# Routed tiles of two sizes, the first shared chunk inside the last attention steps, and the last routing links between rectifications

**Profiler page.** How to read it: one execution, slowest core, us unless ns; L and a number is a source line. 1 busy time by engine, 2 the same in 40 slices (tenths; PEclk the granted TensorE clock), 3 DMA queues, 4 the chain that set the end, 5 groups by cost and what they waited for, 6 DMA issues and landing times.

```text
span 895.0 us, 22261 instructions
## 1 busy us (share of the span) xinstructions
PE 838.8 (94%) x7696; PEld 572.5 (64%) x7696; DVE 720.3 (80%) x1786; ACT 574.5 (64%) x1164; POOL 500.3 (56%) x615
## 2 busy tenths in 40 slices
PE   2779999999999999999999889999999999999995
PEld 1334544455544555455444668999999999999985
DVE  6768999999999999999995477777777777777672
ACT  2148888888888888888878533554554455455441
POOL 6211434426666776667577564055555555555497
PEclk9999999999999999999999999999999999999998
DMA  6565555555555556556431035254554555553396
GB/s 185 136 136 136 109 136 126 122 127 136 150 135 131 134 137 152 133 125 158 116 97 44 26 120 165 52 169 147 157 172 151 153 164 160 151 160 109 97 278 217
DMA packets 108356, 123.28 MB, mean 138 GB/s; under 512 B 13462, under 2 KB 81174, under 8 KB 108246
## 3 DMA queue, kind: packets, MB, share of 16 engines
q1 hardware_dynamic: 99158, 102.70, 44.0%
q0 software_dynamic: 9088, 19.15, 6.3%
HBM read 69.91 MB, written 51.00 MB: 135 GB/s over the span
## 4 chain that ended last, share of the span: by engine, by line
PE 76%; DVE 8%; POOL 6%; issue 5%; DMA 2%; SPq 1%; ACT 1%; POOLq 0%; DVEq 0%; ACTq 0%
PE ps_o L742 13%; PE ps_s L708 12%; PE ps_s L868 11%; PE ps_st L884 6%; PE ps_o L884 6%; PE ps_turn L884 5%; PE ps_st L868 3%; DVE neg_max L1133 3%; PE ps_st L731 3%; POOL row_place L656 2%; PE ps_shared L697 2%; PE ps_shared L850 2%; PE ps_turn L688 2%; PE ps_turn L684 2%; PE ps_turn L754 2%
## 5 line engine op out<-in xcount | busy, mean ns | idle before, releaser
L1133 DVE TENSOR_REDUCE neg_max<-ps_s 128x2 f32<-128x512 f32 x512 | 337.0, 679 | 29.1 <-PE ps_s L708 24.7
L944 ACT ACTIVATE prob_place<-ps_st 128x512 f32<-128x512 f32 x512 | 292.5, 602 | 49.3 <-PE ps_st L731 44.5
L647 POOL DMA_INDIRECT pair_rows<-y,mark_row x156 | 149.7, 960 | 141.3 <-DVE mark_row L1320 77.1
L708 PE MATMUL ps_s<-k_place,place 48*128 48x256 bf16 x1024 | 183.2, 283 | 23.3 <-DMA k_place<-k_parts 9.0
L731 PE MATMUL ps_st<-place,k_place 51*128 51x256 bf16 x1024 | 179.0, 276 | 1.9 <-ACT prob_place L944 1.4
L1012 ACT ACTIVATE k_place<-prob_place 128x512 f32<-128x512 f32 x148 | 93.2, 631 | 124.6 <-DVE prob_place L1303 116.3
L708 PEld LDWEIGHTS ps_s<-k_place,place 48*128 48x128 bf16 x1024 | 66.5, 95 | 126.8 <-issue 60.9
L575 POOL DMA_INDIRECT slot_rows<-row_place,choice_row x128 | 125.8, 983 | 38.6 <-issue 35.5
L742 PE MATMUL ps_o<-prob_place,v_aug 128*32 128x256 f32 x2048 | 145.1, 391 | 0.0
L1303 DVE TENSOR_SCALAR prob_place<-ps_s 128x512 f32<-128x512 f32 x165 | 113.7, 691 | 10.5 <-PE ps_s L868 5.8
L868 PE MATMUL ps_s<-xT_parts,fc_parts 128*128 128x512 f32 x351 | 90.7, 402 | 0.0
(11 more groups left out here) (166 smaller groups left out, 1423.6 us busy)
## 6 DMA issues: line engine op xcount, KB each, us to landing
k_parts<-qk_place SPq DMA_DIRECT2D x96, 128.0 KB
place<-q_parts SPq DMA_DIRECT2D x64, 192.0 KB, 4.1
k_place<-k_parts SPq DMA_DIRECT2D x64, 192.0 KB, 4.5
place<-slot_rows SPq DMA_DIRECT2D x39, 272.0 KB, 3.2
place<-in_w_fc SPq DMA_DIRECT2D x39, 256.0 KB, 3.2
place<-in_w_proj SPq DMA_DIRECT2D x39, 256.0 KB, 2.6
row_place<-pair_rows SPq DMA_DIRECT2D x32, 256.0 KB, 3.2
q_parts<-qk_place SPq DMA_DIRECT2D x32, 192.0 KB
```

The source lines that it names most:

```text
L647: pool.indirect_dma_start(out=pair_rows, out_offset=bass.IndirectOffsetOnAxis(mark_row[:, j % V, q:q + 1], 0), in_=y[:, j % V, q, :], in_o ...
L708: done = pe.matmul(ps_s[S_BANK[h]][:, q, :], q_stack[part, b % U, h // 2, q * P:(q + 1) * P], k_stack[part, b % U, h // 2, :], start=True, ...
L944: act.activation(probs[:, other(h) % 8, :, :], ps_st[h % 2][:, :, :], ACT.Exp, scale=SCALE).then_inc(exp_done, 1)
L1133: dve.tensor_reduce(neg_max[:, b % 2, :, h], ps_s[S_BANK[h]][:, :, :], AX.X, ALU.max, negate=True).then_inc(max_done, 1)
```

**Timings so far.**

- time, median of three runs (lowest, highest): 899.13 us (898.36, 899.94)
- profiled execution: its time, its span: 896.91 us, 895.0 us
- TensorE matmul busy: 838.8 us, 94%
- VectorE busy: 720.3 us, 80%
- ScalarE busy: 574.5 us, 64%
- GpSimd busy: 500.3 us, 56%
- mean granted TensorE clock: 0.991

**Task.**

```python
x = x + attention(layernorm(x), wq, wk, wv, wo, bo)
flat = layernorm(x).reshape(T, D)                      # T = 8192, D = 128
probs = softmax(flat @ router_w.T)
topk_p, topk_i = top_k(probs, 2)
topk_w = topk_p / maximum(topk_p.sum(-1, keepdims=True), 1e-9)
combine = zeros((T, 8)).at[arange(T)[:, None], topk_i].add(topk_w)
for e in range(8):                                     # d_ff = 512
    out = out + square(relu(flat @ w_fc[e].T)) @ w_proj[e].T * combine[:, e:e + 1]
out = out + square(relu(flat @ shared_fc.T)) @ shared_proj.T
x = x + out
```

**Change tried.** Routed work is now 40 tiles: 32 of 512 rows and 8 of 256, every fifth tile a small one, with a table of two kinds of entries computed with fewer dependent operations. The 8 closing fills of unused rows are halved. Up- and down-projection are cut into pieces. The four up pieces of chunk 0 stand in step 32 and its four down pieces in step 33, with VectorE doing its rectification and squaring. After the steps TensorE begins with two up pieces of chunk 1 and the transposition of the last heads, ahead of the wait for normalised rows. The last group's links stand between rectifications of chunks 2 and 3, and the table is finished after the rectification of chunk 6 instead of chunk 5.

```diff
-    TILES = (TOP_K * T - E) // TILE + E
-    MOST = T // TILE
+
+
+    HALF_TILE = TILE // 2
+    BIG, SMALL = TOP_K * T // TILE, E
+    TILES = BIG + SMALL
+    MOST = T // HALF_TILE
+    PAD = 4
...
+    def small(j):
+        return j % 5 == 4
+
+    def entry_of(j):
+        return BIG + j // 5 if small(j) else j - j // 5
+
+    def blocks(b):
+        return Q // 2 if routed(b) is not None and small(routed(b)) else Q
+
+    def blocks_added(n, j):
+        return sum(blocks(tile_of(i)) for i in range(n, j, V))
...
+        def ps_h(b, f):
+            return (s_bank[f % 2] if b == 0 else [s_bank[0], s_bank[1], s_bank[2], st_bank[0]][f])[:, :]
+
+        def ps_y(b):
+            return (s_bank[2] if b == 0 else [st_bank[1], ps_turn, ps_o][b % V])[:, :].rearrange("p (q d) -> p q d", d=D)
...
+        LAST_SLOT = {n: 0 if n < 2 else 3 + (n - 2) // 3 if n < 25 else 13 + (n - 24) // 3 for n in range(LINKS)}
...
+        def exp_at(t, h):
+            g = t // U - 2
+            return g if t % U == 0 and 0 <= g < GROUPS - 1 and h == (1 if g == GROUPS - 2 else 4) else None
...
+        FIRST_UP = {(DRAIN - 2, 3): 0, (DRAIN - 2, 6): 1, (DRAIN - 2, 8): 2, (DRAIN - 2, 13): 3}
+        FIRST_DOWN = {(DRAIN - 1, 0): 0, (DRAIN - 1, 3): 1, (DRAIN - 1, 6): 2, (DRAIN - 1, 8): 3}
+        FIRST_SQUARE = {(DRAIN - 2, 4): 0, (DRAIN - 2, 7): 1, (DRAIN - 2, 9): 2, (DRAIN - 2, 14): 3}
...
+                fill_slots(sp.value_load(tail_row[0:1, e:e + 1], min_val=e * ROOM, max_val=e * ROOM + T), HALF_TILE)
...
+                    if (t, h) in FIRST_UP:
+                        up_piece(0, FIRST_UP[t, h])
+                    if (t, h) in FIRST_DOWN:
+                        down_piece(0, FIRST_DOWN[t, h])
...
+            def up_piece(b, f):
+                j = routed(b)
+                if f == 0:
+                    if b == 0:
+                        pe.wait_ge(shared_loaded, 32)
+                        pe.wait_ge(sfc_ready, 1)
+                        pe.wait_ge(max_done, B * H)
+                    if b == 1:
+                        pe.wait_ge(exp_done, B * H)
+                        pe.wait_ge(relu_done, FC)
+                    if j is not None:
+                        wait(pe, fc_ready, j + 1)
+                    wait(pe, xT_ready, b + 1)
+                if b == 1 and f == 2:
+                    pe.wait_ge(y_kept, 1)
+                wait(pe, relu_done, FC * b + f - (1 if b == 0 else 3))
+                n_rows = blocks(b) * P
+                for n, (w, a) in enumerate(PRODUCTS):
+                    weights = sfc_parts[:, w, f * P:(f + 1) * P] if j is None else fc_parts[
+                        :, j % V, w, f * P:(f + 1) * P]
+                    last = pe.matmul(ps_h(b, f)[:, 0:n_rows], weights, xT_parts[:, b % V, a, 0:n_rows],
+                                     start=n == 0, stop=n == len(PRODUCTS) - 1)
+                last.then_inc(h_done, 1)

+            def down_piece(b, q):
+                j = routed(b)
+                if q == 0:
+                    if b == 1:
+                        pe.wait_ge(conc_ready, B)
+                    if b == 2:
+                        pe.wait_ge(counts_kept, GROUPS)
+                    if j is not None:
+                        wait(pe, proj_loaded[j % V], 16 * (j // V + 1))
+                    wait(pe, hid_done, FC * (b + 1))
+                    wait(pe, y_kept, b + 1 - V)
+                for f in range(FC):
+                    last = pe.matmul(ps_y(b)[:, q, :], hid[b % V][:, f, q * P:(q + 1) * P],
+                                     proj_sb[:, f, :] if j is None else proj[:, j % V, f, :],
+                                     start=f == 0, stop=f == FC - 1, skip_group_check=True)
+                if q == blocks(b) - 1:
+                    last.then_inc(y_done, 1)
...
+            up_piece(1, 0)
+            up_piece(1, 1)
+            oT(B - 1)
             xn2T_use(t)
-            oT(B - 1)
-            up(0)
+            up_piece(1, 2)
             concT_use(t)
+            up_piece(1, 3)
             project_o(t)
             route(t)
-            up(1)
-            down(0)
+            down(1)
             xn2T_use(t + 1)
-            up(2)
+            up_piece(2, 0)
             route(t + 1)
-            down(1)
+            for f in range(1, FC):
+                up_piece(2, f)
             up(3)
             count(GROUPS - 1)
             down(2)
...
+            def high_first(b):
+                c = chunk_of(b)
+                if b == 0:
+                    for n in range(2):
+                        dve.wait_ge(parts_stored[n], STORED * (B // 2))
+                    dve.wait_ge(qk_lo_ready, B)
+                    dve.wait_ge(v_done, B)
+                dve.tensor_copy(xT_parts[:, b, 0, :], xn2T_all[:, c * C:(c + 1) * C]).then_inc(xT_hi_ready, 1)
+
+            def square_first(f):
+                wait(dve, h_done, f + 1)
+                wait(dve, hid_done, f - 1)
+                dve.tensor_scalar(first_relu[:, f % 2, :], ps_h(0, f), 0.0, None, ALU.max).then_inc(relu_done, 1)
+                wait(dve, relu_done, f + 1)
+                wait(dve, scoresT_done, (B - 2) * H)
+                dve.tensor_tensor(hid[0][:, f, :], first_relu[:, f % 2, :], first_relu[:, f % 2, :],
+                                  ALU.mult).then_inc(hid_done, 1)
...
-            link(g - 1, LINKS - 1)
-            low(0)
+            rectify_piece(1, 0)
+            rectify_piece(1, 1)
             reciprocals(B - 1)
             normalise(B - 1)
-            low(1)
-            rectify(0)
+            rectify_piece(1, 2)
+            rectify_piece(1, 3)
             residual(B - 1)
             stats_out(B - 1)
             mean_variance_out(B - 1)
             low(2)
-            rectify(1)
-            finish(0)
+            finish(1)
+            rectify_piece(2, 0)
+            for n in range(2):
+                link(g, n)
+            rectify_piece(2, 1)
             low(3)
-            rectify(2)
-            for n in range(25):
+            for n in range(2, 6):
                 link(g, n)
-            finish(1)
+            rectify_piece(2, 2)
+            for n in range(6, 9):
+                link(g, n)
+            rectify_piece(2, 3)
+            for n in range(9, 13):
+                link(g, n)
+            rectify_piece(3, 0)
+            for n in range(13, 17):
+                link(g, n)
+            rectify_piece(3, 1)
+            for n in range(17, 21):
+                link(g, n)
+            rectify_piece(3, 2)
+            for n in range(21, 25):
+                link(g, n)
+            rectify_piece(3, 3)
             for n in range(25, LINKS):
                 link(g, n)
+            finish(2)
+            low(4)
             dve.wait_ge(route_links, LINKS * GROUPS)
             dve.tensor_copy(tail_row[:, :], next_slot[:, 0, :]).then_inc(tails_ready, 1)
-            rectify(3)
-            low(4)
-            finish(2)
             rectify(4)
             count_tiles()
+            end_tiles()
             low(5)
             finish(3)
             rectify(5)
-            table_of_tiles()
+            tile_experts()
             low(6)
             finish(4)
-            for b in range(6, ALL):
+            rectify(6)
+            table_of_tiles()
+            low(7)
+            finish(5)
+            rectify(7)
+            low(8)
+            finish(6)
+            for b in range(8, ALL):
```

More of the change, by code:

```diff
@@ L220, in build @@
         first_come = sb("first_come", [P, 1, E])
-        limit_i = sb("limit_i", [P, MOST], I32)
-        limit = sb("limit", [P, 1, MOST])
+        limit_i = sb("limit_i", [P, E, MOST], I32)
+        limit = sb("limit", [P, E, MOST])
         over = sb("over", [P, E, MOST])
[L224 to L228, removed]
+        sums = [sb(f"sums{n}", [P, 2, PAD + E]) for n in range(2)]
+        ends = sb("ends", [P, 2, PAD + E])
+        taken = sb("taken", [P, 2, E + 1])
+        next_big = sb("next_big", [P, E])
+        stride = sb("stride", [P, 2, E])
+        tile_i = sb("tile_i", [P, 2, TILES], I32)
+        tile_f = sb("tile_f", [P, 2, TILES])
         ended = sb("ended", [P, TILES, E])
@@ L375, in build @@
         EVEN = GROUPS - 3
[L377 to L384, removed]
         def scatters_at(t):
-            return [b for b in range(B) if t == b + 2 * U + (4 if b // U < EVEN else 2)]
+            if t >= DRAIN - 2:
+                return range(B - 10 + 2 * (t - DRAIN + 2), B - 8 + 2 * (t - DRAIN + 2))
+            return [b for b in range(B - 10) if t == b + 2 * U + (4 if b // U < EVEN else 2)]
+        LAST_SLOT = {n: 0 if n < 2 else 3 + (n - 2) // 3 if n < 25 else 13 + (n - 24) // 3 for n in range(LINKS)}
         def links_at(t, h):
@@ L392, in links_at, with count_at @@
                 s = (t - (U * g + 2 * U)) * H + h
-                slots = link_slots(g)
+                slots = LAST_SLOT if g == GROUPS - 2 else EVEN_SLOT if g < EVEN else LATE_SLOT
                 found += [(g, n) for n in sorted(slots) if slots[n] == s]
```

(117 more changed lines are left out.)

121 lines of the change are left out of this document (67 added, 54 removed).

**Estimate beforehand.** The prediction took TensorE to set the routed phase and to have holes between attention and the steady phase. It took 8 us for the routed phase and 7 for the end phase from 899.1 us: 884 us, range 874 to 893.

**After the run.** Change in run time: -1.2%.

The changed kernel takes 888.22 us (median of 4 runs, 887.49 to 889.68), the kernel before 899.06 us (898.36 to 899.94). The ratio is 0.9881, 95% interval 0.9864 to 0.9898: 10.8 us faster, inside the predicted range of 874 to 893 us and 4 us above the predicted 884 us.

The account below looks back on a forecast made before the run.

Parts of the forecast that it names:

- TensorE sets the routed phase, 20 us less work of it: Routed phase: TensorE runs without a gap, 6.8 us a tile; new tile sizes cut its work from 265 to 245 us.
- A stall of about 1.5 us behind each of 8 small tiles, 12 us in all: Routed phase: a half tile's down-projection, about 0.2 + 1.8 us, cannot cover the next tile's 3.8 us row preparation.
- 8 us from the routed phase: Routed phase: 20 us less TensorE work, less 12 us of new stalls, makes it 8 us faster.
- 6 to 7 us from the end phase: Between attention and the steady phase: moved chunk 0 and filled TensorE holes, less a late table, save 6 to 7 us.
- a late table: End phase: table ready only behind the rectification of chunk 6, so the first rows may arrive about 3 us late.
- Chunk 0 in the last two steps: Last two steps, 2.35 us idle in 20: they grow by perhaps 4 us, the end phase shrinks by 6.4.
- Up-projection pieces and links in holes: End phase: with earlier transposition of the heads, they fill another 5 to 7 us of TensorE holes.
- the chance of 0.93 for faster: Whole kernel: chance 0.93 of faster, against 0.03 within 0.2% and 0.04 slower.
- The prediction's way to the other side, 902 us: Waits of 3 us or more at both small-tile neighbours, chunk 0's full 6.4 us delay, late table: about 902 us.

**Why the prediction came out as it did.**

The main cause of the measured 10.8 us: 32 tiles of 512 rows and 8 of 256 give TensorE less to do than 39 of 512. With the two tile sizes alone, in the old order, the kernel took 884.23 us against 898.65 us before (ratio 0.9837), more than the whole change gains (888.22 against 899.06 us in another session); with the new order alone it took 900.95 us, the ratio 1.0016 not told apart from 1.

- **TensorE sets the routed phase, 20 us less work of it: right in mechanism, a little large in size.** The small tile takes half the time in the trace, 1.07 us for nine up-projection matmuls in place of 2.07 us, and 16 down-projection matmuls in place of 32. From the first routed up-projection to the start of the last down-projection TensorE's busy time fell by 18.5 us (316.1 to 297.6).
- **A stall of about 1.5 us behind each of 8 small tiles, 12 us in all: right that it comes and where, a little large in size.** The rows of the next large tile are ready for the up-projection only 3.8 us after TensorE begins to turn them, and the small tile's 0.44 + 1.8 us on TensorE do not cover that. The prediction gave as reason that they can be turned only behind their predecessor's up-projection; the trace shows that the first half of the 3.8 us passes because ScalarE is still squaring that predecessor, and only the last 2.0 us are copies and subtractions. There are seven stalls of 1.28 us, 8.9 us, and one of 1.08 us ahead of the second closing chunk. With one column in place of 512 copied and subtracted of the weights for the tiles behind the small ones, each of the seven fell to 0.66 us and the kernel took 885.05 us; with the same work left out at other tiles it took 889.53 us.
- **8 us from the routed phase: right for TensorE, in part because two sizes that were off cancel.** In the stretch above 18.5 us less work and 10.3 us more waits (11.3 against 1.0) make 8.3 us, where the prediction had 20 and 12 (881.76 - 564.58 = 317.2 us before, 876.32 - 567.41 = 308.9 after). To the end of the span the gain was 10.8 us. The last 2.6 us are a term the sum did not have: before, the chain that ended last ran on GpSimd's pair sums, which began at 847.43 us and took 43 us without a wait; now they begin at 837.83 us and wait 1.3 and 1.7 us for VectorE's last outputs, so the closing chunks set the end.
- **6 to 7 us from the end phase: this step failed.** It became 3.7 us longer. Already the sum was off: its terms were 6.4 us for the moved work less 4 us of longer steps, 5 to 7 us of holes, and 3 us for a late table, which make 4.4 to 6.4 us. All three terms missed.
  - Chunk 0 in the last two steps was to cost 4 us against the idle time there; it cost 7.0 us. TensorE's idle time in that stretch was 1.9 us and fell to 0.6 us, and chunk 0 cut into eight pieces between the attention's matmuls took 8.0 us of TensorE, where in one piece it takes 6.3 us. With the tile sizes alone this stretch kept its 23.9 us.
  - Up-projection pieces and links in holes were to give 5 to 7 us. From the last value products to the end of the last shared up-projection TensorE took 10.7 us less, of which 6.4 us are the moved chunk, so 4.3 us. The last group's final link ended no earlier (528.5 us against 528.0).
  - The table, finished behind chunk 6's rectification, came at 551.7 us against 549.2. The rows were issued 6 us behind it in both kernels, now 2.5 us later than before, close to the 3 us of the sum. But TensorE also came to them 4.6 us sooner than before, so it waited 4.56 us, and the work behind the wait ran 2.8 us slower: 7.4 us in place of 3. With the table finished one chunk earlier the wait was 0.24 us, the end phase 5.8 us shorter, and the kernel took 883.58 us. That is only 0.6 us under the tile sizes alone: even with the table in time, the new order is worth next to nothing.
- **The clock behind a wait.** The trace has transposes of 1.11 us behind the wait of 4.56 us and 0.44 us elsewhere, and 5.71 against 3.57 us for the down-projection. The granted clock from 560 to 570 us was 0.68 of full, which is a mix of the levels of 1.2 and 2.4 GHz. The Trainium skill, "TensorE: Matmul & The Clock Gate", section "What's actually happening", says that the gate sets the clock by how busy the engine has been recently; by that rule, the trace agrees, with 0.68 behind 4.56 idle us and 1.00 with the table finished early.
- **884 us against 888.22 us: near in part by luck.** The end phase missed by 10.7 us (+3.7 for -7). What made up for it was in no term: 2.6 us at the end of the kernel, 0.9 us before the last maximum of scores, and the difference between medians and profiles, as the medians are 10.8 us apart and the profiled spans 8.0. The range held; the chance of 0.93 for faster was borne out by the tiles, not by the new order. The prediction's way to the other side, 902 us, does not follow from its terms: waits of 3 us at both neighbours of 8 tiles would be 48 us, which gives 927 us (899 - 20 + 48) before anything in the end phase.

Not settled: tile sizes alone gained 14.4 us in the medians and 12.1 us in the profiled spans; the kernel before varied by 5 us between its 19 runs. The changed kernel itself was timed only in the first session, so its distance from the tile sizes alone, 888.22 against 884.23 us, is one between sessions. Where in the order chunk 0 would be free was not tried, nor loading the first rows ahead of the weights.

**What to carry to other kernels.**

Cutting padding with some smaller tiles pays where TensorE sets the time, but the preparation of the next tile doesn't shrink with it: compare that chain, with what its engines still have to do first, with the short tile's cover, here 3.8 us against 2.2, before counting the gain. Work moved into a stage where the same engine is busy nearly nine tenths only moves the cost: here 6.3 us of work cost 7.0 us. Look instead for what the later stage waits for. A table or index that starts a string of loads is best finished first: here a table 4.4 us earlier made the end phase 5.8 us shorter. And work that makes TensorE arrive sooner gains nothing where the rows it then needs arrive no sooner.

**What the runs showed of the hardware.**

- In all five profiles with a wait of 4.56 to 5.98 us on TensorE the work behind it ran slower: by the timeline, transposes of 1.11 us in place of 0.60 and a down-projection of 4.8 to 6.0 us in place of 3.73. With a wait of 0.24 us it did not. A stall of 1.28 us in each 32 us left the granted clock at 1.00. The length of one wait alone does not decide: in the kernel before, 1.82 us of wait at 548 us came ahead of nine matmuls in 3.57 us, but 2.25 us of wait at 499 us, with a clock of 1.00 from 490 to 510 us, came ahead of a few short transposes and nine matmuls in 2.33 us.
- Pieces of TensorE work put between matmuls of another kind cost more than in one run: three up-projection matmuls 0.90 us to the next instruction against 0.69, eight down-projection matmuls 1.09 us against 0.89 (3.57 / 4).
- Up-projection matmuls of 256 columns run at twice the pace of 512, each with its own 128x128 weights (nine in 1.07 us against 2.07), so the weight loads did not set the pace.
- An operation with half the columns costs more than half on the other engines: 0.42 us against 0.69 for a rectification, and 0.42 against 0.63 for a square.
